# Constant products on TensorE inside the attention stage of a graph-and-feed-forward kernel

## The chip, the cores and the metric

The kernel runs on one core of a Trainium2 chip. The metric is the device time of one execution in microseconds (us); the number quoted is the median of three runs. A second source is one execution taken by the hardware profiler, from which the trace and its views come.

## The reference, cut to what matters

Four layers follow one another, each added to its input: a graph attention over 50,000 edges, a feed-forward of the tokens with the highest scores, a geometric graph layer over the same edges, and a mixture of experts. The change lies in the first layer:

```
K, V, Q = ...                                  # [N=3125, 4 heads, 64]
mod_k  = K[src] + 0.2 * rel_w[edge_type]
scores = sum(Q[dst] * mod_k, -1) / 8           # one per edge and head
w      = softmax of scores over the edges with the same dst
agg    = segment_sum(w * V[src], dst)          # [N, 4 * 64]
```

What the change adds is no part of this: its products go to places that nothing reads.

## The kernel before, in words

The edges come sorted by destination, in 416 tiles of 128 edges; the destinations lie in 25 node tiles of 125 nodes. build_attention handles four tiles in a step (U = 4, `STEPS` = 104), and eight steps make a chunk (`CS` = 8, 13 chunks), over which the running maximum of the softmax is worked out. All five engines run through the steps in a written-out order and meet at semaphores. In step `now` they do the following.

- GpSimd (POOL) gathers the keys and values of four tiles (L966), up to three steps ahead. SyncE (SP) queues one load of destination and type rows (L977) and one store of the one-hot matrices (L982).
- VectorE (DVE) runs, in this order: `make` (L1100, one-hot rows of a later step), `add(v - 1, 2)` (L1140), `modify` (L1109, keys plus relation), `add(v - 1, 3)`, `one_hot` (L1128), `multiply` (L1116, times the queries, signals `s_prod`), `add(v, 0)`, `total` (L1121, the scores, signals `s_sum`), `add(v, 1)`. Here v = now - 11: the sums of a step come eleven steps after its scores. `add(v, u)` adds tile u's products to the aggregate and signals `s_add`.
- TensorE (PE) runs `queries(now + 1)` (L1022, 12 bf16 matmuls into one of two accumulators `ps_q`), `aggregate(v, 0)` (L1042, tiles 0 and 1), `relations(now + 1)` (L1031, 12 small bf16 matmuls), `aggregate(v, 1)` (tiles 2 and 3). The product of tile u waits until `add(v, u - 2)` has freed the accumulator. A float32 product is two MATMUL instructions in the trace.
- ScalarE (ACT) weights the values (L997, L999) for the products of a later step.

At the end of a chunk there is a chain between VectorE and TensorE. In the step with k = now % 8 = 0, TensorE first turns the scores (`turn_scores`, L1048) for VectorE's `in_tile` (L1162, two scans), then `gather_ends` (L1053), `across` on VectorE, `spread_carry` (L1059), `pick`. In the step with k = 1 come `spread_drop` (L1064), `raise_top` on VectorE, `turn_top` (L1069) after the queries, and `lessen` (L1207), which ends the chain (`LESS`). All of these small results lie in one accumulator bank, `ps_c`. TensorE takes its instructions in the order in which they are written.

Of the kernel before, what the change touches and what calls it, by code (L numbers as in the profile page):

```python
# [29 lines left out]
H, HD = 4, 64  # L30
# [4 lines left out]
STEPS = T // U  # L35
# [17 lines left out]
NC = T // CT  # L53
# [823 lines left out]
def build_attention(nc, m, room):  # L877

    W = U * EP
    HW = HD + 1  # L880
    R = 3
    with ExitStack() as ctx:
# [6 lines left out]
        def part(n):  # L889
            used[0] += n  # L890
            return room[:, used[0] - n:used[0]]
# [5 lines left out]
        hot = [part(U * P).rearrange("p (u n) -> p u n", u=U) for _ in range(2)]  # L897
        msg = [part(U * H * HW).rearrange("p (u h d) -> p u h d", u=U, h=H) for _ in range(2)]
# [14 lines left out]
        ps_q = [ctx.enter_context(nc.psum_tensor(f"a_psq{b}", [EP, U, D], F32)) for b in range(2)]  # L913
        ps_r = ctx.enter_context(nc.psum_tensor("a_psr", [EP, 2 * U, HD], F32))
        ps_v = [ctx.enter_context(nc.psum_tensor(f"a_psv{b}", [P, 512], F32)) for b in range(2)]
        ps_c = ctx.enter_context(nc.psum_tensor("a_psc", [128, 512], F32))
# [9 lines left out]
        s_prod = sem("a_prod")  # L926
# [3 lines left out]
        s_mm = sem("a_mm")  # L930
        s_add = sem("a_add")
        s_scaled = sem("a_scaled")
        s_link = sem("a_link")
        s_ch = sem("a_ch")
# [4 lines left out]
        LINKS, CHAIN = 5, 18  # L939
# [4 lines left out]
        def added(s, u):  # L944
            return 1 + s * U + u
# [4 lines left out]
        def node_tiles(s, engine):  # L950
            return node_tiles_of(nc, m, s, engine)
# [60 lines left out]
        @block.tensor  # L1012
        def _(pe):
            def queries(s):
                b = s % 2
                pe.wait_ge(s_ht, s + 1)
                tiles = node_tiles(s, ENGINE.PE)
                if s >= 2:
                    pe.wait_ge(s_prod, s - 1)
                for u, j in enumerate(tiles):  # L1020
                    for k in range(3):
                        last = pe.matmul(ps_q[b][:, u, :], ht[b][0:P, u * EP:(u + 1) * EP], m.q[:, j, k, :],  # L1022
                                         start=k == 0, stop=k == 2)
                last.then_inc(s_q, 1)

            def relations(s):
                if s >= 1:
                    pe.wait_ge(s_kmod, s)
                for u in range(U):
                    for k in range(3):  # L1030
                        last = pe.matmul(ps_r[:, u, :], ht[s % 2][0:NREL, W + u * EP:W + (u + 1) * EP],  # L1031
                                         m.rel_b[:, k, :], start=k == 0, stop=k == 2)
                last.then_inc(s_rel, 1)

            def aggregate(s, half):
                b = s % 2
                if half == 0:
                    pe.wait_ge(s_hot, s + 1)
                    pe.wait_ge(s_wv, s + 1)
                for u in (2 * half, 2 * half + 1):  # L1040
                    pe.wait_ge(s_add, added(s, u) - 1)
                    pe.matmul(ps_v[u % 2][:, 0:H * HW], hot[b][:, u, :],  # L1042
                              msg[b][:, u, :, :].rearrange("p h d -> p (h d)"), start=True, stop=True
                              ).then_inc(s_mm, 1)

            def turn_scores(c):
                pe.wait_ge(s_sum, CS * (c + 1))
                pe.transpose(ps_x, sc[c % 3].rearrange("p t h -> p (t h)"), m.ident[:, :]).then_inc(s_link, 1)  # L1048

            def gather_ends(c):  # L1050
                pe.wait_ge(s_ch, CHAIN * c + ENDS)
                for side in range(2):
                    last = pe.matmul(ps_e[:, side * CT:(side + 1) * CT], ends[:, side, :], m.tsel[:, :],  # L1053
                                     start=True, stop=True)
                last.then_inc(s_link, 1)

            def spread_carry(c):
                pe.wait_ge(s_ch, CHAIN * c + RIGHT)
                pe.matmul(ps_i, m.hsel_t[:, :], carry.rearrange("h c t -> h (c t)"), start=True, stop=True  # L1059
                          ).then_inc(s_link, 1)  # L1060

            def spread_drop(c):
                pe.wait_ge(s_ch, CHAIN * c + DIAG)
                pe.matmul(ps_f, over[:, :], diag[:, :], start=True, stop=True).then_inc(s_link, 1)  # L1064

            def turn_top(c):
                pe.wait_ge(s_ch, CHAIN * c + TOP)
                pe.wait_ge(s_fac, c + 1)
                pe.transpose(ps_m, top, m.ident[:, :]).then_inc(s_link, 1)  # L1069

            queries(0)
            relations(0)
            for now in range(STEPS + LAG + 1):
                c, k, v = now // CS - 1, now % CS, now - LAG - 1
                if k == 0 and 0 <= c < NC:
                    turn_scores(c)
                if k == 1 and 0 <= c < NC:
                    spread_drop(c)
                if now + 1 < STEPS:
                    queries(now + 1)  # L1080
                if k == 0 and 0 <= c < NC:
                    gather_ends(c)
                if k == 1 and 0 <= c < NC:
                    turn_top(c)
                if v >= 0:
                    aggregate(v, 0)
                if k == 0 and 0 <= c < NC:
                    spread_carry(c)
                if now + 1 < STEPS:
                    relations(now + 1)  # L1090
                if v >= 0:
                    aggregate(v, 1)

        @block.vector
        def _(dve):
# [1714 lines left out]
def build(nc, a, out):  # L2810

    m = Memory()
    with ExitStack() as top:
        def sb(name, shape, dt=F32, to=top):
            return to.enter_context(nc.sbuf_tensor(name, shape, dt))

        def dram(name, shape, dt=F32):
            return nc.dram_tensor(name, shape, dt, kind="Internal").ap()

        m.rec_d = dram("rec_d", [TX * EP, REC])  # L2820
        m.dst_rows_d = dram("dst_rows_d", [ER_T, EP])
        m.lo_rows_d = dram("lo_rows_d", [ER_T, EP], BF16)
        m.nt_d = dram("nt_d", [T], I32)
        m.kv_d = dram("kv_d", [N, 2 * D])
        m.rows_d = dram("rows_d", [STEPS, 2 * U * EP], BF16)
        m.hot_d = dram("hot_d", [STEPS, EP, U, P])
        m.wts_d = dram("wts_d", [128, 832])
        m.h_d = dram("h_d", [N, D + 256])
        m.h2_d = dram("h2_d", [N, D])
        m.list_d = dram("list_d", [ETX * EP, 3])  # L2830
        m.x_d = dram("x_d", [N + EP, D])

        m.ident = sb("ident", [128, 128])
        m.ones = sb("ones", [128, 128])
        m.before = sb("before", [128, 128])
        m.after = sb("after", [128, 128])
        m.iota = sb("iota", [128, 128])
        m.part = sb("part", [128, 1])
        x_room = sb("x", [128, NT * D])
        m.x = x_room[0:P, :].rearrange("p (j d) -> p j d", d=D)  # L2840
        edges = top.enter_context(ExitStack())
        m.node_tile = sb("node_tile", [1, T], I32, to=edges)
        m.rec = sb("rec", [EP, TX, REC], to=edges)
        m.src = sb("src", [EP, TX], U32, to=edges)
        rows = lambda ap: ap.rearrange("(j p) d -> p j d", p=P)
        vec = lambda ap, n=P: ap.rearrange("(o d) -> o d", o=1).to_broadcast([n, ap.shape[0]])
        half = lambda ap: ap.rearrange("(k p) n -> p k n", p=128)

        build_constants(nc, m)
        agg_room = sb("agg0", [128, NT * H * (HD + 1)], to=edges)  # L2850
        m.agg = agg_room[0:P, :].rearrange("p (j h d) -> p j h d", h=H, d=HD + 1)
        m.h = agg_room[0:P, 0:NT * D].rearrange("p (j d) -> p j d", d=D)
        m.mean = sb("mean", [P, NT], to=edges)
        m.rstd = sb("rstd", [P, NT], to=edges)
        build_l0(nc, m, a, x_room, rows, vec, half)
        m.unit = sb("unit", [EP, TX, 3], to=edges)
        m.unit2 = sb("unit2", [EP, TX], to=edges)
        m.w_all = sb("w_all", [128, 832], to=edges)
        m.w_h, m.w_o, m.w_s = m.w_all[:, 0:64], m.w_all[:, 64:256], m.w_all[0:64, 768:832]
        build_dense(nc, m, a, rows, vec, half)  # L2860
        with ExitStack() as c0:
            m.agg = sb("agg", [P, NT, D], to=c0)
            build_geometric(nc, m)
        edges.close()
        build_tail(nc, m, a, out, rows)
# [27 lines left out]
```

## Time and the profile before

| | us |
|---|---|
| median of three runs | 3130.97 |
| lowest and highest run | 3125.95, 3131.48 |
| span of the profiled execution, first to last instruction | 3318.0 |
| of it: sort and projections | 0 to 760 |
| attention, without sums at first | 760 to 850 |
| attention, full steps | 850 to 1520 |
| attention, last sums | 1520 to 1585 |
| token feed-forward and other dense work | 1585 to 1960 |
| geometric layer | 1960 to 2650 |
| experts | 2650 to 3318 |

The profiled execution has no other time of its own than this span. It is 187 us longer than the median of the runs, so a duration from the trace is a duration of that slower execution. The clock that the trace shows for TensorE is the granted share of 2.4 GHz: 1.00 is 2.4 GHz and 0.50 is 1.2 GHz, and a value between them is a mean over a stretch that had both.

### The profile page before, as it was taken

What the parts mean: (1) busy time and instruction counts of PE and PEld (TensorE: products, weight loads), DVE (VectorE), ACT (ScalarE), POOL (GpSimd) and SP (SyncE); (2) the same over time, 40 slices, a digit from 0 to 9 for tenths busy, and PEclk for the clock granted to TensorE, in tenths of its full rate; (3) what the DMA queues carried; (4) which work ended last, traced back from release to release, by engine and by line L of the source; (5) the groups of instructions that cost most, each with busy time, mean ns of one, the idle gap of its engine ahead of it and who ended that gap; (6) DMA issues with size and microseconds to landing.
All of it is one profiled execution on the core that took longest, in us unless ns stands there. A gap on an engine that the chain in (4) does not pass through costs nothing. (4 is left out here: it accounts for less than half of the span.)

```text
span 3318.0 us, 46937 instructions
## 1 busy us (share of the span) xinstructions
PE 2517.3 (76%) x13339; PEld 1883.0 (57%) x13339; DVE 2245.1 (68%) x5246; ACT 1406.5 (42%) x5149; POOL 1489.7 (45%) x1404
## 2 busy tenths in 40 slices
PE   6545666534677777777369969999999879999997
PEld 3434444422444444444247746666666667799997
DVE  8655555626788888887688849999999952022221
ACT  1000000000455555557242338888888822233332
POOL 0566666625555555541000046666666304344342
PEclk9966566656788888888679979999999969999999
DMA  4222332375676767764500066666666571322223
GB/s 113 64 59 76 87 88 75 90 39 182 192 213 213 216 211 216 222 203 109 117 0 1 10 192 200 198 199 199 197 199 197 133 223 25 87 36 38 38 37 66
DMA packets 288291, 419.61 MB, mean 126 GB/s; under 512 B 118887, under 2 KB 200651, under 8 KB 287720
## 3 DMA queue, kind: packets, MB, share of 16 engines
q0 software_dynamic: 91456, 234.61, 24.9%
q1 hardware_dynamic: 167218, 180.43, 20.5%
q10 hardware_dynamic: 29366, 1.56, 0.8%
q8 instruction: 115, 1.88, 0.2%
q14 instruction: 136, 1.11, 0.1%
HBM read 358.58 MB, written 61.03 MB: 126 GB/s over the span
## 5 line engine op out<-in xcount | busy, mean ns | idle before, releaser
L1314 POOL DMA_INDIRECT g_rows<-h_d,src x416 | 455.4, 1095 | 647.9 <-POOLq L74 418.4
L966 POOL DMA_INDIRECT a_strip<-kv_d,src x416 | 403.3, 969 | 419.6 <-DVE x L1109 190.5
L326 POOL DMA_INDIRECT rec_d<-o_rec_in,o_place x392 | 399.4, 1019 | 284.4 <-DVE o_place L554 154.7
L997 ACT ACTIVATE x<-a_strip,x 128x64 f32<-128x64 f32 x1664 | 408.4, 335 | 219.7 <-PE a_psv L1042 168.0
L1042 PE MATMUL a_psv<-x 128*125 128x260 f32 x832 | 318.0, 489 | 168.2 <-issue 94.6
L410 PE MATMUL o_ps_base<-o_run,o_lo_hot_t 125*128 125x26 f32 x782 | 168.8, 369 | 208.2 <-DVE o_run L540 104.8
L1042 PEld LDWEIGHTS a_psv<-x 128*125 128x125 f32 x832 | 155.9, 224 | 258.3 <-issue 143.6
L410 PEld LDWEIGHTS o_ps_base<-o_run,o_lo_hot_t 125*128 125x128 f32 x782 | 156.9, 298 | 217.9 <-issue 109.1
L1412 PE MATMUL g_psa<-g_msg,g_hot 128*125 128x256 f32 x832 | 232.3, 403 | 58.0 <-issue 53.8
L1412 PEld LDWEIGHTS g_psa<-g_msg,g_hot 128*125 128x125 f32 x832 | 140.3, 188 | 173.9 <-issue 159.9
L1022 PE MATMUL a_psq<-q,a_ht 125*128 x1248 | 217.7, 335 | 22.1 <-DVE a_ht L1100 15.6
L1140 DVE TENSOR_TENSOR agg<-agg,a_psv 125x260 f32 x416 | 173.9, 418 | 76.9 <-DMA lo_rows_d<-o_turned_b 42.0
L2475 DVE TENSOR_TENSOR e_w1s<-e_psy,e_room 128x256 f32<-128x256 f32 x56 | 23.8, 425 | 290.4 <-PE e_psy L2678 290.4
L2569 POOL DMA_INDIRECT x_d<-e_w1s,e_listed x56 | 110.4, 1971 | 225.3 <-DVE e_w1s L2477 217.6
L2666 PE MATMUL e_psh<-e_w1s,e_h_t 128*128 128x128 f32 x1792 | 209.3, 275 | 0.0
L2678 PE MATMUL e_psy<-e_w,e_w2s 128*128 x896 | 204.3, 382 | 3.8 <-DMA e_w<-in_L_ffn_W2p 3.8
L2666 PEld LDWEIGHTS e_psh<-e_w1s,e_h_t 128*128 128x128 f32 x1792 | 204.6, 192 | 0.2
L1022 PEld LDWEIGHTS a_psq<-q,a_ht 125*128 125x128 bf16 x1248 | 144.3, 116 | 92.4 <-issue 40.9
L2678 PEld LDWEIGHTS e_psy<-e_w,e_w2s 128*128 128x128 f32 x896 | 167.2, 192 | 24.8 <-issue 4.0
L2748 ACT ACTIVATE e_w2s<-e_psh,e_b 128x128 f32<-128x128 f32 x448 | 128.5, 368 | 121.7 <-PE e_psh L2666 121.6
L1458 DVE TENSOR_TENSOR agg<-agg,g_psa 125x256 f32 x416 | 168.2, 404 | 3.3 <-PE g_psa L1412 2.1
L373 ACT ACTIVATE q<-o_qf 125x256 bf16<-125x256 f32 x75 | 31.0, 414 | 297.8 <-DVE o_qf L622 209.1
(436 smaller groups left out, 5506.2 us busy)
## 6 DMA issues: line engine op xcount, KB each, us to landing
a_row<-rows_d SPq DMA_DIRECT2D x104, 256.0 KB
hot_d<-x SPq DMA_DIRECT2D x104, 250.0 KB
g_hot<-hot_d SPq DMA_DIRECT2D x104, 250.0 KB
o_row<-dst_rows_d SPq DMA_DIRECT2D x98, 256.0 KB
o_row_lo<-lo_rows_d SPq DMA_DIRECT2D x98, 128.0 KB
e_w<-in_L_ffn_W1p SPq DMA_DIRECT2D x8, 1024.0 KB
e_w<-in_L_ffn_W2p SPq DMA_DIRECT2D x8, 1024.0 KB
a_strip<-kv_d,src POOLq DMA_INDIRECT x416
```

What stands on the lines that cost most here:

```text
L326: pool.indirect_dma_start(out=m.rec_d[:, :], out_offset=bass.IndirectOffsetOnAxis(ap=place[s % RP][:, u:u + 1], axis=0), in_=rec_in[:, U * ...
L410: last = pe.matmul(ps_base[b][:, u * NH:(u + 1) * NH], lo_hot_t[b][0:P, u, :], table, start=True, stop=True)
L966: pool.indirect_dma_start(out=strip[:, lane.start + u, place:place + 2, :].rearrange("p a d -> p (a d)"), out_offset=None, in_=m.kv_d[:, : ...
L997: act.activation(msg[b][:, u, h, 0:HD], strip[:, lane.start + u, place, h * HD:(h + 1) * HD], ACT.Copy, scale=w[:, k * U + u, h:h + 1])
L1022: last = pe.matmul(ps_q[b][:, u, :], ht[b][0:P, u * EP:(u + 1) * EP], m.q[:, j, k, :], start=k == 0, stop=k == 2)
L1042: pe.matmul(ps_v[u % 2][:, 0:H * HW], hot[b][:, u, :], msg[b][:, u, :, :].rearrange("p h d -> p (h d)"), start=True, stop=True).then_inc(s ...
L1140: dve.tensor_tensor(agg, agg, ps_v[u % 2][:, 0:H * HW], ALU.add).then_inc(s_add, 1)
L1314: pool.indirect_dma_start(out=rows[r][:, u, 64:576], out_offset=None, in_=m.h_d[:, :], in_offset=bass.IndirectOffsetOnAxis(ap=m.src[:, s * ...
L1412: last = pe.matmul(ps_a[k][:, u % 2, :], hot[s % RH][:, u, :], msg[s % RM][:, u, :], start=True, stop=True)
L1458: dve.tensor_tensor(m.agg[:, j, :], m.agg[:, j, :], ps_a[u // 2][:, u % 2, :], ALU.add).then_inc(s_sum, 1)
L2666: last = pe.matmul(ps_h[b][:, c * EP:(c + 1) * EP], own[b][:, k, c * 128:(c + 1) * 128], xt[b][:, k, :], start=k == 0, stop=k == 1)
L2678: last = pe.matmul(ps_y[b][:, 0:D], ht[b][:, c, :], w2[:, e, c, :], start=c == 0, stop=c == NF - 1)
```

## The change

A new helper makes n float32 products of the constant identity with 256 constant columns. It is called twice in a step: once before tile 2's product, into the first half of `ps_c`, in the steps with k of 2 or more; and with n = 2 before tile 3's product, into the part of `ps_q` that `multiply` of this step has read. Each call has a wait in front of it, on `LESS` of the last chunk's chain and on `s_prod` of this step. For that `aggregate` is split by tile. The five constant matrices, which had a tile each, become slices of one tile, so that 256 neighbouring columns can be named. No other instruction is changed.

```diff
-            def aggregate(s, half):
+            def aggregate(s, u):
                 b = s % 2
-                if half == 0:
+                if u == 0:
                     pe.wait_ge(s_hot, s + 1)
                     pe.wait_ge(s_wv, s + 1)
-                for u in (2 * half, 2 * half + 1):
-                    pe.wait_ge(s_add, added(s, u) - 1)
-                    pe.matmul(ps_v[u % 2][:, 0:H * HW], hot[b][:, u, :], ...
+                pe.wait_ge(s_add, added(s, u) - 1)
+                pe.matmul(ps_v[u % 2][:, 0:H * HW], hot[b][:, u, :], ...
+
+            def keep_busy(to, n):
+                for _ in range(n):
+                    pe.matmul(to, m.ident, m.shapes[:, 0:2 * 128], start=True, stop=True)
...
                 if v >= 0:
                     aggregate(v, 0)
+                    aggregate(v, 1)
                 if k == 0 and 0 <= c < NC:
                     spread_carry(c)
                 if now + 1 < STEPS:
                     relations(now + 1)
+                if k >= 2 and c < NC:
+                    if c >= 0:
+                        pe.wait_ge(s_ch, CHAIN * c + LESS)
+                    keep_busy(ps_c[:, 0:2 * 128], 1)
                 if v >= 0:
-                    aggregate(v, 1)
+                    aggregate(v, 2)
+                if now < STEPS:
+                    pe.wait_ge(s_prod, now + 1)
+                    keep_busy(ps_q[now % 2][:, 0, :], 2)
+                if v >= 0:
+                    aggregate(v, 3)
...
-        m.ident = sb("ident", [128, 128])
-        m.ones = sb("ones", [128, 128])
-        m.before = sb("before", [128, 128])
-        m.after = sb("after", [128, 128])
-        m.iota = sb("iota", [128, 128])
+        m.shapes = sb("shapes", [128, 5 * 128])
+        m.ident, m.ones, m.before, m.after, m.iota = [m.shapes[:, i * 128:(i + 1) * 128] for i in range(5)]
```

## Rows read from the trace of the kernel before

**Rows 1.** The page: the span, and TensorE's granted clock in 40 slices.

```profile
span 3318.0 us, 46937 instructions
...
PEclk9966566656788888888679979999999969999999
```

**Rows 2.** Windows: length; busy PE, PEld, DVE, ACT, POOL; clock, DMA share, GB/s.

```profile
760.00:850.00 90.00, 41.74 (x313) 28.83 (x314) 56.46 (x69) 7.21 (x29) 52.83 (x55) 0.63 0.65 197
850.00:1520.00 670.00, 492.91 (x2992) 312.08 (x2991) 571.88 (x1023) 370.51 (x1561) 350.48 (x362) 0.82 0.73 213
```

**Rows 3.** Waits of VectorE, 850 to 1520: total us, times, longest.

```profile
DVE agg L1140 <- DMA lo_rows_d<-o_turned_b: 42.0, 22, 4.7
DVE a_ht L1100 <- remote: 31.4, 25, 3.2
DVE agg L1140 <- PE a_psv L1042: 16.4, 26, 1.6
```

**Rows 4.** Timeline of one step without waits (k = 2): start, us, engine, line.

```profile
1204.40 1.21 DVE L1116 TENSOR_TENSOR x<-x,a_psq 128x1024 f32<-128x1024 f32 x1
...
1204.82 0.52 PE L1031 MATMUL a_psr<-rel_b,a_ht 64*128 64x64 bf16 x12
...
1206.01 0.70 PE L1042 MATMUL a_psv<-x 128*125 128x260 f32 x2 [0.67 <-DVE agg L1140]
...
1207.47 0.70 PE L1042 MATMUL a_psv<-x 128*125 128x260 f32 x2 [0.76 <-issue]
...
1209.19 0.41 DVE L1140 TENSOR_TENSOR agg<-agg,a_psv 125x260 f32 x1
...
1209.49 1.11 PE L1042 MATMUL a_psv<-x 128*125 128x260 f32 x4
...
1210.46 1.21 DVE L1116 TENSOR_TENSOR x<-x,a_psq 128x1024 f32<-128x1024 f32 x1
```

**Rows 5.** Timeline of the step after it (k = 3): waits in brackets.

```profile
1213.17 0.43 DVE L1140 TENSOR_TENSOR agg<-agg,a_psv 125x260 f32 x1 [1.51 <-DMA lo_rows_d<-o_turned_b]
...
1213.65 1.23 PE L1042 MATMUL a_psv<-x 128*125 128x260 f32 x2 [2.59 <-issue]
...
1216.06 0.49 DVE L1100 TENSOR_SCALAR a_ht<-a_row,part 128x1024 bf16<-128x1024 bf16 x1 [1.00 <-remote]
```

**Rows 6.** Windows before, in and after that wait.

```profile
1204.40:1210.40 6.00, 4.57 (x35) 2.87 (x33) 6.00 (x11) 4.33 (x20) 4.07 (x5) 1.00 0.82 209
1210.40:1213.40 3.00, 0.66 (x13) 0.40 (x12) 1.49 (x3) 1.85 (x9) 2.39 (x3) 1.00 0.85 277
1213.60:1220.20 6.60, 6.32 (x20) 4.02 (x20) 5.59 (x9) 3.82 (x16) 2.25 (x4) 0.50 0.54 185
```

**Rows 7.** Timeline of the end of a chunk (k = 7, 0 and 1).

```profile
1243.66 0.29 DVE L1162 COPY x<-a_psc 128x128 f32<-128x128 f32 x1 [0.51 <-issue]
...
1250.18 0.70 PE L1042 MATMUL a_psv<-x 128*125 128x260 f32 x2
...
1252.06 1.23 PE L1042 MATMUL a_psv<-x 128*125 128x260 f32 x2 [1.17 <-issue]
...
1253.72 2.74 PE L1022 MATMUL a_psq<-q,a_ht 125*128 x12
...
1256.47 1.74 PE L1042 MATMUL a_psv<-x 128*125 128x260 f32 x4
...
1257.69 0.42 DVE L1140 TENSOR_TENSOR agg<-agg,a_psv 125x260 f32 x1 [0.67 <-PE a_psv L1042]
```

**Rows 8.** Windows of the same stretch.

```profile
1247.30:1250.90 3.60, 1.81 (x18) 0.99 (x16) 3.48 (x10) 0.30 (x2) 2.86 (x3) 1.00 0.66 130
1251.10:1254.40 3.30, 2.35 (x8) 1.48 (x9) 3.27 (x11) 0.57 (x4) 0.95 (x1) 0.50 0.87 318
1254.50:1257.80 3.30, 3.30 (x15) 2.48 (x12) 2.63 (x5) 3.30 (x15) 1.65 (x2) 0.50 0.27 96
```

**Rows 9.** Timeline of another chunk's k = 0 step, clock already low there.

```profile
1192.66 2.55 PE L1042 MATMUL a_psv<-x 128*125 128x260 f32 x4
```

More of the change, by code:

```diff
@@ L1033, in relations @@
                 last.then_inc(s_rel, 1)
-            def aggregate(s, half):
+            def aggregate(s, u):
                 b = s % 2
-                if half == 0:
+                if u == 0:
                     pe.wait_ge(s_hot, s + 1)
                     pe.wait_ge(s_wv, s + 1)
-                for u in (2 * half, 2 * half + 1):
-                    pe.wait_ge(s_add, added(s, u) - 1)
-                    pe.matmul(ps_v[u % 2][:, 0:H * HW], hot[b][:, u, :],
-                              msg[b][:, u, :, :].rearrange("p h d -> p (h d)"), start=True, stop=True
-                              ).then_inc(s_mm, 1)
+                pe.wait_ge(s_add, added(s, u) - 1)
+                pe.matmul(ps_v[u % 2][:, 0:H * HW], hot[b][:, u, :],
+                          msg[b][:, u, :, :].rearrange("p h d -> p (h d)"), start=True, stop=True
+                          ).then_inc(s_mm, 1)
+            def keep_busy(to, n):
+                for _ in range(n):
+                    pe.matmul(to, m.ident, m.shapes[:, 0:2 * 128], start=True, stop=True)
             def turn_scores(c):
```

## Prediction

> **What bounds the kernel now.** I read the page first, for the span and the slices of TensorE's clock: in the attention stage it stands at 0.6 to 0.8 where the later stages have 0.9 or more [rows 1]. That looks like a loss. Whether it is one is seen from the stage itself, so I cut it into windows. In the 670 us of full steps VectorE is busy for 571.9 us, TensorE for 492.9, ScalarE and GpSimd for less, and the mean clock is 0.82 [rows 2]. VectorE is thus the engine that is nearest to bounding the stage, and the 98 us in which it waits are all that any other engine can give back.
>
> The waits of VectorE say who could [rows 3]. 42.0 us before L1140 are put down to a DMA that ran long before, so the releaser is another one; 31.4 us stand before L1100 with no releaser found; only 16.4 us, in 26 waits, are put down to a product of TensorE.
>
> Then the steps in order of time. In a step without waits (k = 2) VectorE goes from one L1116 to the next in 6.06 us and is busy in all of it [rows 4], at the clock 1.00 [rows 6]. TensorE has 1.4 us idle in such a step: 0.67 before tile 2's product and 0.76 before tile 3's, each ended by VectorE's sums, not by its own work [rows 4]. In the next step the long waits come: 1.51 us before L1140 and 1.00 before L1100 [rows 5]. What the reader is to see is the order: in the window in which the first of them falls the clock is still 1.00, and it is 0.50 only in the window behind it [rows 6]. TensorE had slowed down because it stood still; it did not stand still because it was slow.
>
> The third place is the end of a chunk [rows 7]. Here TensorE is waiting for VectorE's chain in k = 0, and the clock falls from 1.00 to 0.50 while it does so [rows 8]. The queries of k = 1 then take 2.74 us, the next two products 1.74, and VectorE waits 0.67 us for the first of them [rows 7]. This is the one wait that the trace ties to a low clock.
>
> **The change part by part.** *The products.* Two per step in 104 steps make 208; one in each step up to 111 with k of 2 or more makes 14 x 6 = 84; together 292. The trace has none of 256 constant columns; the nearest is L1042 with 260. Four of its instructions take 1.11 us and two 0.70 at the full clock [rows 4], so one more product costs 0.41 us. At the low clock 1.74 or 2.55 us for four against 1.23 for two [rows 7, 9] gives 0.51 to 1.32; as a product at half the clock must take at least twice as long, I take 0.82 of this. 292 products are 120 us of TensorE at the full clock and 239 at the low one, beside 177 us that TensorE is idle in the full steps (670 - 492.9) [rows 2].
>
> *In a step without waits.* The single product lies between L1031, which ends at 1205.34, and tile 2's product at 1206.01: 0.41 in 0.67 us. The two lie between 1206.71 and 1207.47: 0.82 in 0.76 us [rows 4]. They could make tile 3's product late by 0.06 us, or by 0.3 if the small bf16 products end later than they are recorded. Its sum is L1140 at 1209.19, 1.0 us after the product's end at 1208.17, and the queries behind it are used a whole step later. Cost 0 at the full clock, and no gain: the step is VectorE's. What hides it is that 1.0 us. At the low clock the three products take 2.5 us against 1.4 of room, and the 1.0 us covers nearly all that is left; so 0 to 0.1 us a step, and I take 0.
>
> *The added waits.* `s_prod` of this step is given by L1116, which on VectorE stands before the sum that tile 2's product has waited for already; in the first eleven steps, which have no such products, the queries that come next wait for the same count. `LESS` of the chunk is given in k = 1, before the sum that tile 3's product of that step waits for. Behind either wait stand tile 3's product, then the next step's chain products and queries; none of them is held by the wait itself. 0. Nor does the move of the five constants into one tile add an instruction. 0.
>
> *The first steps* (760 to 850), without sums: TensorE is busy for 42 of 90 us [rows 2]; 11 steps with at most three products, 0.82 each, add 27 us to it, which fit. 0.
>
> *From k = 7 into k = 0.* `turn_scores` is queued behind tile 3's product, and VectorE already waits 0.51 us for it at L1162 [rows 7]. The 0.06 us of above, or 0.16 with products of 0.46, would be added here, at 12 chunk ends: 0 to 2 us. I take 0.
>
> *From k = 0 to k = 1.* The two products stand between tile 2's product, which ends at 1250.88, and tile 3's at 1252.06: 1.17 us of room [rows 7]. The clock falls at about 1251 [rows 8], so one of the two runs at each level: 0.41 + 0.82 = 1.23, and tile 3's product is 0.06 us late. Where the clock was low already, all four instructions follow one another without a gap [rows 9], and the products make it, and what follows, 1.64 us late. Loss 0 to 1.64 x 12 = 20 us. I take a quarter of a microsecond at each end, nearer to the first row since chunk ends like that one are the more common: +3.
> The gain at the same place: with TensorE busy in the window 1251 to 1254 (2.35 of 3.30 us at the low clock now) the clock may be back before the queries of k = 1. Then up to 0.67 us goes, x 12 = 8 us. The other end is all that VectorE waits for TensorE's products, 16.4 us in 91 of 104 steps [rows 3], or 19 for all 104 (11 steps lie before 850, 2 behind 1520). I take 6, three quarters of the 8: the wait needs only 0.67 of the 1.4 us that faster queries would bring forward.
>
> *The waits of 42.0 and 31.4 us* [rows 3] stay, since they begin at the full clock [rows 6].
>
> Sum: 0 + 3 - 6 = -3 us. The profiled execution would go from 3318 to 3315. It is 187 us, 6%, longer than the median of the runs, so part of its waits may not be in the runs at all. The terms of the sum come from steps without the unexplained waits, so I carry the difference over: 3131 - 3 = 3128.
>
> **The rivals.** *The low clock is the bound.* For it: 0.82 over 670 us means that the clock is low for 36% of the stage, 241 us. Against it: the order of rows 6, and only 16.4 us of waits that name TensorE. If the products keep the clock up and those waits go, the gain is 19 us: 3112. If the 73.4 us of the unexplained waits were TensorE's slowness too, 103 us (89.8 x 104 / 91): 3028. The Trainium skill, "TensorE: Matmul & The Clock Gate", section "HAM oscillation — how this bites in real kernels", counts as the penalty half of the time at the low clock, which by its formula would be an estimated 120 us here, and by its section "What's actually happening" TensorE is slow by default and only work releases it. The trace agrees on the two levels and on the fall after a pause; it doesn't agree that the whole penalty is on the path, as VectorE fills the fast steps by itself.
>
> *The products stand in the way.* Slower: they sit in the queue ahead of tile 3's product, the next step's `spread_drop` and its queries. It decides at k = 0, once the clock is low when the first of the two starts: then 1.64 us at each of 12 ends, less the 0.67 us that a clock coming back earlier returns at some of them. All late is +20: 3151. For it: rows 9. Against it: in rows 7 there was room. The same page of the Trainium skill, in "The mechanism" of its part on packing small matmuls, says that matmuls start and end strictly in order, so nothing behind a filler can pass it; the rows here start in written order too.
>
> *More instructions, longer waits.* The unexplained waits recur every few steps, 22 and 25 times in 91 [rows 3]. If they come from the number of TensorE's instructions, 6 more beside some 32 matmuls a step lengthen them by 19%: 73.4 x 0.19 = +14 us, 3145. The trace neither shows nor excludes it; they may belong to profiled executions only.
>
> **How the numbers follow.** My forecast, VectorE fills the stage and little changes, has 0.50; the clock is the bound 0.22; the products stand in the way 0.16; more instructions 0.12. The range goes from just below the first rival's near end to the second rival's time: 3108 to 3152. Outside lie the first rival's far end and most of the way to it, 0.1, and a loss that adds up from several steps, 0.1. What this kernel's runs can tell from no change is about 0.2%, 6 us. The forecast reaches from -8 to +5 (the whole 8 of gain and no loss; 10 of loss and 5 of gain), so 0.08 of it falls under faster and none under slower; with 0.22 of the first rival that is 0.30 faster. The two slower rivals make 0.24 when I leave 0.04 of them within 6 us. The rest, 0.46, is the same.
>
> **What would show it.** In the profile after: 584 more MATMUL instructions; the mean clock of the full steps nearer to 1; VectorE's waits on L1140 and L1100 without a named product much as before; steps without waits still about 6 us; the wait before L1140 in k = 1 shorter than 0.67 us where the clock came back, and up to 2.3 where it did not. I am wrong if steps that were filled by VectorE get longer, which would mean that the products are not hidden, or if the unexplained waits shrink with the clock up, which would mean that it caused them.

## The result and the profile after

The changed kernel takes 3121.93 us (median of 10 runs, 3118.78 to 3124.55) against 3130.51 (10 runs, 3125.95 to 3134.27): 0.9973 [0.9965, 0.9981], 8.6 us less by the medians. The brackets hold the 95% interval of the ratio. Forecast were 3128 us and a range of 3108 to 3152.

The span of the profiled execution is 3121.8 us where that of before was 3318.0 [rows 1]. The runs of the two kernels differ by only 9 us, and the old span was 187 us above its own runs. I therefore profiled the kernel before once more, without an edit; its span is 3124.5. From here on "before" is that second profile. Lines shift by 13 in VectorE's code: L1116 is L1129 after, L1140 is L1153, L1162 is L1175; `aggregate`'s product is L1041, the constant products are L1047, the product of `turn_scores` is L1051.

The page of the kernel before, second profile: span, busy time of the engines, granted clock of TensorE in 40 slices.

```profile
span 3124.5 us, 46937 instructions
...
PE 2477.4 (79%) x13339; PEld 1856.3 (59%) x13339; DVE 2238.1 (72%) x5246; ACT 1406.8 (45%) x5149; POOL 1491.6 (48%) x1404
...
PEclk9966666657898988886899899999999889999998
```

The same lines of the changed kernel.

```profile
span 3121.8 us, 48105 instructions
...
PE 2565.3 (82%) x13923; PEld 1937.1 (62%) x13923; DVE 2238.5 (72%) x5246; ACT 1405.3 (45%) x5149; POOL 1487.8 (48%) x1404
...
PEclk9966566658999999996799899999999889999998
```

There are 584 more matmuls, two for each of the 292 products, and the slices from 780 to 1400 us stand at 9 where they varied between 8 and 9. Windows of the stage: first eleven steps, full steps. The columns are those of rows 2. Before:

```profile
704.00:758.40 54.40, 36.83 (x281) 24.90 (x280) 48.88 (x64) 6.63 (x29) 41.59 (x43) 0.66 0.80 254
758.40:1344.90 586.50, 458.81 (x3023) 295.06 (x3022) 570.91 (x1029) 372.17 (x1569) 353.47 (x364) 0.89 0.81 244
```

After:

```profile
707.30:762.80 55.50, 44.38 (x336) 31.97 (x336) 49.05 (x64) 6.77 (x29) 42.40 (x44) 0.88 0.81 252
762.80:1343.70 580.90, 541.73 (x3523) 366.49 (x3523) 569.65 (x1029) 372.07 (x1568) 352.78 (x363) 0.96 0.82 246
```

The clock of the full steps rises from 0.89 to 0.96, and they are 5.6 us shorter. VectorE, which filled 571 of 586.5 us before, now fills 570 of 581: what went is mostly its waiting. Its waits in the full steps (total us, times, longest), before:

```profile
DVE agg L1140 <- PE a_psv L1042: 6.9, 16, 0.7
DVE x L1162 <- PE a_psc L1048: 5.6, 11, 0.5
```

After:

```profile
DVE x L1175 <- PE a_psc L1051: 5.6, 11, 0.5
DVE agg L1153 <- PE a_psv L1041: 2.7, 4, 0.7
```

The long waits of rows 3, 42.0 and 31.4 us, are in neither. The waits for tile sums fall by 4.2 us; with 1.3 us less of VectorE's busy time (570.91 - 569.65) that is 5.5 of the 5.6. The 16 waits of before are 6 in k = 1 (3.2 us) and 10 in other steps (3.7 us, eight of them about 0.4). The ten are gone; the four that are left stand in k = 1.

Each of the 16 waits comes behind a fall of the clock. Counted in the trace's record of the granted clock, it falls from 1.00 to 0.50 24 times in the full steps of before: 11 times in k = 0, and 13 times in steps with k of 2 to 7, of which ten are followed by one of the ten waits. After, it falls 11 times, each time in k = 0.

The ten come where rows 4 to 6 led me to expect none. Windows of the kernel before over four neighbouring parts of its middle steps (k = 5 and 6):

```profile
1125.30:1130.90 5.60, 4.16 (x33) 2.55 (x32) 5.60 (x10) 3.93 (x18) 3.81 (x4) 1.00 0.89 281
1131.10:1134.70 3.60, 2.33 (x20) 1.23 (x18) 3.60 (x8) 2.07 (x10) 2.85 (x3) 1.00 0.91 249
1134.90:1138.10 3.20, 3.20 (x15) 2.41 (x15) 3.05 (x4) 3.20 (x14) 1.94 (x3) 0.50 0.90 318
1138.30:1142.80 4.50, 4.02 (x33) 2.62 (x33) 4.46 (x8) 2.35 (x11) 2.58 (x3) 1.00 0.89 266
```

Timeline of the same stretch:

```profile
1132.63 0.70 PE L1042 MATMUL a_psv<-x 128*125 128x260 f32 x2 [0.51 <-DVE agg L1140]
...
1134.09 0.70 PE L1042 MATMUL a_psv<-x 128*125 128x260 f32 x2 [0.76 <-DVE agg L1140]
...
1134.63 2.70 PE L1022 MATMUL a_psq<-q,a_ht 125*128 x12
...
1137.12 1.59 PE L1042 MATMUL a_psv<-x 128*125 128x260 f32 x4
...
1138.34 0.42 DVE L1140 TENSOR_TENSOR agg<-agg,a_psv 125x260 f32 x1 [0.39 <-PE a_psv L1042]
...
1140.82 1.61 PE L1022 MATMUL a_psq<-q,a_ht 125*128 x12
```

VectorE is busy without a break until 1134.7, and no product is late for it; TensorE's longest pause is 0.76 us. Yet the clock goes from 1.00 to 0.50. The queries then take 2.70 us instead of 1.61, the next two products 1.59 us, and VectorE waits 0.39 us: the pattern of the chunk end in rows 7, in the middle of a chunk. The same kind of step in the changed kernel:

```profile
1132.77 1.21 DVE L1129 TENSOR_TENSOR x<-x,a_psq 128x1024 f32<-128x1024 f32 x1
...
1133.79 0.70 PE L1047 MATMUL a_psc<-shapes 128*128 128x256 f32 x2
1134.38 0.70 PE L1041 MATMUL a_psv<-x 128*125 128x260 f32 x2
1134.91 1.03 PE L1047 MATMUL a_psq<-shapes 128*128 128x256 f32 x4
1135.84 0.70 PE L1041 MATMUL a_psv<-x 128*125 128x260 f32 x2
1136.38 1.75 PE L1022 MATMUL a_psq<-q,a_ht 125*128 x12
...
1138.48 1.21 DVE L1129 TENSOR_TENSOR x<-x,a_psq 128x1024 f32<-128x1024 f32 x1
```

The pauses of 0.67 and 0.76 us [rows 4] are filled, and the step has 5.71 us from one L1129 to the next, with no wait. For every k, I took the mean length of a step (from one L1116 or L1129 to the next, over the ten whole chunks of the full steps) and the mean clock in it. Worked out so from the timelines:

| k | 0 | 1 | 2 | 3 | 4 | 5 | 6 | 7 |
|---|---|---|---|---|---|---|---|---|
| before, us | 8.45 | 6.33 | 6.08 | 5.71 | 5.80 | 5.82 | 5.88 | 7.65 |
| before, clock | .61 | .93 | .98 | .95 | .94 | .92 | .93 | .97 |
| after, us | 8.45 | 6.22 | 6.08 | 5.72 | 5.71 | 5.72 | 5.71 | 7.60 |
| after, clock | .78 | .95 | 1.00 | 1.00 | 1.00 | 1.00 | 1.00 | 1.00 |

Of 0.51 us a chunk, 0.41 are gained in k = 4 to 7 and 0.11 in k = 1. At the chunk end the clock still falls, as the timeline of the changed kernel shows there (k = 0 and 1):

```profile
1103.63 0.70 PE L1041 MATMUL a_psv<-x 128*125 128x260 f32 x2
1104.17 1.49 PE L1047 MATMUL a_psq<-shapes 128*128 128x256 f32 x4
1105.49 1.23 PE L1041 MATMUL a_psv<-x 128*125 128x260 f32 x2
1107.16 1.88 PE L1022 MATMUL a_psq<-q,a_ht 125*128 x12
1108.99 1.04 PE L1041 MATMUL a_psv<-x 128*125 128x260 f32 x4
```

The two products run in 1.49 us, partly at the low clock, and the clock is back before most of the queries: 1.88 us instead of the 2.74 of rows 7. The tile products behind them take 1.04, and VectorE's sum behind those starts without a wait here.

### The profile page after: what moved, and what is told of

Same layout as the page of the kernel before. It is cut to its first block and busy times, and to the rows that moved or that the text cites. A ratio compares the mean times of both kernels' runs of the same rounds, so it can differ in the third digit from the quotient of the medians.

```text
span 3121.8 us, 48105 instructions
## 1 busy us (share of the span) xinstructions
PE 2565.3 (82%) x13923; PEld 1937.1 (62%) x13923; DVE 2238.5 (72%) x5246; ACT 1405.3 (45%) x5149; POOL 1487.8 (48%) x1404
## 5 line engine op out<-in xcount | busy, mean ns | idle before, releaser
L1041 PE MATMUL a_psv<-x 128*125 128x260 f32 x832 | 273.8, 431 | 32.6 <-DVE agg L1153 20.3
L410 PE MATMUL o_ps_base<-o_run,o_lo_hot_t 125*128 125x26 f32 x782 | 162.1, 359 | 120.5 <-DVE o_run L540 120.5
L410 PEld LDWEIGHTS o_ps_base<-o_run,o_lo_hot_t 125*128 125x128 f32 x782 | 150.3, 287 | 130.2 <-DVE o_run L540 130.2
L1041 PEld LDWEIGHTS a_psv<-x 128*125 128x125 f32 x832 | 135.5, 194 | 115.8 <-DVE agg L1153 88.6
L1022 PE MATMUL a_psq<-q,a_ht 125*128 x1248 | 178.4, 288 | 15.6 <-DVE a_ht L1113 15.6
L1153 DVE TENSOR_TENSOR agg<-agg,a_psv 125x260 f32 x416 | 172.7, 415 | 20.1 <-PE a_psv L1041 16.6
L1022 PEld LDWEIGHTS a_psq<-q,a_ht 125*128 125x128 bf16 x1248 | 123.4, 100 | 69.7 <-issue 32.1
```

The lines of the kernel that those rows point to most:

```text
L410: last = pe.matmul(ps_base[b][:, u * NH:(u + 1) * NH], lo_hot_t[b][0:P, u, :], table, start=True, stop=True)
L1041: pe.matmul(ps_v[u % 2][:, 0:H * HW], hot[b][:, u, :], msg[b][:, u, :, :].rearrange("p h d -> p (h d)"), start=True, stop=True).then_inc(s ...
L1153: dve.tensor_tensor(agg, agg, ps_v[u % 2][:, 0:H * HW], ALU.add).then_inc(s_add, 1)
```

## The experiments

A time is the median of 5 or 11 executions, except in number 1, which is one execution. Numbers 1 to 4, 5 to 8 and 9 to 12 each have their own runs of the kernel before beside them, on another chip each time: 3126.88 us, 3131.05 and 3126.62. So times are compared within such a set. All kernels do the whole computation; the constant products, more or fewer, are read by nobody. Where a difference is given from a ratio, it is what the ratio lacks to 1, times the kernel before.

**1. The kernel before, profiled again** (no edit).

> The kernel before, unchanged, profiled once more, since its first profiled execution was 187 us longer than its runs and the one of the changed kernel is not. If the unexplained waits (42.0 and 31.4 us) belonged to that one execution alone, the span is now about 3129 us, VectorE's waits in the full steps are the 0.67 us at k = 1 and the 0.5 us at k = 7 of each chunk and little else, some 13 us in all, and the mean clock of the full steps is over 0.82. If they belong to the kernel, the span is again near 3318 and the change removed them.

The execution took 3126.38 us with a span of 3124.5. Its waits, shown above, have no 42.0 and 31.4 us. Those waits and most of the 98 us in which VectorE waited [rows 2] were of that one execution. Why it was slow stays open; it was slow ahead of the attention too, where the first L1116 starts at 778.9 us against 704.0 here.

**2. Products in the first eleven steps alone.**

```diff
-                if k >= 2 and c < NC:
+                if k >= 2 and c < NC and now <= LAG:
...
-                if now < STEPS:
+                if now <= LAG:
```

> The products in the first eleven steps alone (no sums there). Theory A (the 8.6 us were won at the chunk ends, where the clock is back before the queries of k = 1): 0 us, 3130. Theory B (they were won in the first steps, whose clock was 0.63 in the first trace of before and is near 1 now): -4 to -9 us, 3122 to 3126.

3127.45 us, 1.0004 [0.9995, 1.0013]: between 1.6 us less and 4.1 more, so no gain that could be measured, and theory B is out. The clock of these steps, 0.66 before, was 0.88 and not near 1 in the trace of the change.

**3. Only the pair in k = 0 and 1, at the chunk ends.**

```diff
-                if k >= 2 and c < NC:
+                if False:
...
-                if now < STEPS:
+                if LAG < now < STEPS and k < 2:
```

> The two products in the steps with k = 0 and k = 1 alone, after the first eleven. Theory A: -5 to -8 us, 3122 to 3126, and the wait before L1140 at k = 1 gone at some seven of eleven chunk ends. Theory B: 0. Theory C (the products of the steps before hold the clock up for longer into k = 0): 0 to -2.

3127.38 us, 0.9996 [0.9987, 1.0005]: between 4 us less and 2 us more. Theory A asked for 5 to 8 us. The place that I thought of carries at most 4 us of the gain, and perhaps none.

**4. Products in the middle steps alone** (k of 2 or more, behind the first eleven).

```diff
-                if k >= 2 and c < NC:
+                if k >= 2 and c < NC and now > LAG:
...
-                if now < STEPS:
+                if LAG < now < STEPS and k >= 2:
```

> The three products in the steps with k of 2 to 7 alone, after the first eleven. Theories A and B: 0 us, since VectorE fills these steps. Theory C: -4 to -8 us, with the clock falling later in k = 0 than in the kernel before.

3122.35 us, 0.9979 [0.9970, 0.9988]: 4.5 us less by the medians, 6.6 by the ratio. Its interval and that of number 3 have only 0.9987 to 0.9988 in common. The window of its full steps:

```profile
759.70:1341.40 581.70, 533.17 (x3438) 355.28 (x3437) 569.55 (x1028) 372.08 (x1568) 354.48 (x364) 0.94 0.82 246
```

581.7 us against 580.9 for the whole change and 586.5 before. The gain of the change is that of the middle steps. Its size is what theory C forecast, but not its place: the clock of k = 0 is 0.65 against 0.61 before. What is gone are the falls of the clock in the middle steps, 13 before and none here, and the ten waits behind them; the 11 waits for tile products that are left, 3.6 us, all stand in k = 1.

**5 and 6. Only the single product, or only the pair, in these steps.** Number 5 is number 4 without the pair, number 6 is number 4 without the single product:

```diff
# 5
-                if LAG < now < STEPS and k >= 2:
+                if False:
# 6
-                if k >= 2 and c < NC and now > LAG:
+                if False:
```

> Of the products of the middle steps (k of 2 to 7) only the single one before tile 2's product. Theory D (in some of these steps the clock falls in the kernel before, and each fall makes VectorE wait 0.2 to 0.4 us for a sum and lengthens the step; the products win by preventing the fall): the clock of the steps with k of 3 to 6 rises from 0.92 to 0.95 to near 1, and -3 to -6 us, 3121 to 3124. Theory E (the added waits and the new place of tile 3's product win, not the work): 0 us, since the wait on s_prod is gone here.

> Of the products of the middle steps only the two before tile 3's product. Theory D: as with all three, -4 to -7 us, 3120 to 3123, clock 1.00 in the steps with k of 3 to 6. Theory E: the same, so this run alone doesn't tell them apart.

3130.11 us, 0.9991 [0.9982, 1.0000], and 3127.51 us, 0.9988 [0.9979, 0.9997]. In both traces the steps with k of 3 to 6 have 5.71 to 5.72 us at the clock 1.00 (over ten whole chunks), and the clock falls in k = 0 alone, so in these two executions one call of the helper a step held it. The times are less than theory D forecast (3 to 6 and 4 to 7 us): 0.9 and 3.5 us by the medians, 2.8 and 3.8 by the ratio, and the interval of number 5 reaches to no gain at all. Yet the full steps of number 5 have 579.5 us in the trace, 7 less than before. The stage ahead of the attention, up to the first L1116 or L1129, took 709.8 us in that execution against 704.0 in the one of before; no edit here touches it.

**7. All products, with 4 columns instead of 256.** Instructions, waits and order are those of the change; TensorE's work is not.

```diff
-                    pe.matmul(to, m.ident, m.shapes[:, 0:2 * 128], start=True, stop=True)
+                    pe.matmul(to[:, 0:4], m.ident, m.shapes[:, 0:4], start=True, stop=True)
```

> All products of the changed kernel with 4 columns in place of 256: the same waits, the same number of instructions and weight loads in the same places, and nearly none of the streamed work. Theory D: the clock stays as in the kernel before (full steps about 0.90) and 0 us, 3127. Theory E: -5 to -8 us as the full change.

3132.96 us, 1.0005 [0.9996, 1.0014]. Window and VectorE's waits of its full steps:

```profile
761.30:1350.60 589.30, 508.51 (x3529) 372.23 (x3527) 570.31 (x1029) 371.72 (x1567) 352.80 (x365) 0.90 0.82 243
```

```profile
DVE agg L1153 <- PE a_psv L1041: 9.0, 20, 1.1
DVE x L1175 <- PE a_psc L1051: 6.2, 11, 1.0
```

The clock is 0.90, as without products, and the waits of the middle steps are back (3.1 us): the clock falls 22 times, 11 of them in steps with k of 3 to 7. Here TensorE's pauses were filled, but with nearly no streamed work: in the step ahead of eight of these 11 falls its longest recorded pause is 0.42 us (the profile models where a matmul ends). So neither the added waits of TensorE nor the split of `aggregate` nor the number of instructions makes the gain. It comes with the work in the products: the columns that TensorE streams are what differs between this kernel and the change. The narrow products may cost a little: VectorE waits in k = 1 at all 11 chunk ends, 5.9 us, where it waited 3.2 before; the time leaves room for 4.4 us.

**8. More: one product before tile 2 and four before tile 3, in the middle steps.** Number 4 with

```diff
-                    keep_busy(ps_q[now % 2][:, 0, :], 2)
+                    keep_busy(ps_q[now % 2][:, 0, :], 4)
```

> The middle steps with one product and four, where the change has one and two. Theory D with the room read from the trace (0.76 us before tile 3's product, 0.82 of work so far, 1.64 now): tile 3's product comes 0.8 us later, its sum still has 0.2 us to spare, but turn_scores behind it comes 0.8 us later at each of 12 chunk ends, +10 us against the three-product middle: about +3, 3130. If TensorE had more room than that, still -6.

3143.55 us, 1.0041 [1.0027, 1.0055], 12.5 us more than the kernel before, where +3 was forecast. Window and waits:

```profile
758.10:1362.00 603.90, 562.35 (x3712) 423.84 (x3711) 572.05 (x1029) 371.31 (x1565) 356.87 (x365) 0.92 0.81 237
```

```profile
DVE x L1175 <- PE a_psc L1051: 16.9, 11, 1.5
DVE agg L1153 <- PE a_psv L1041: 7.4, 13, 1.3
```

The wait for `turn_scores`' product, which stands behind tile 3's, goes from 0.51 to 1.54 us at each of 11 chunk ends: 11.3 us of the 17.4 by which these full steps are longer than before, near the 10 that were forecast. It is the price of products that stand in the way, and k = 7 is the place where it is paid. With the two of the change the same wait has 5.6 us in all, as before: they cost nothing there. What didn't come is the gain: the steps with k of 5 and 6 have 5.85 and 5.88 us, as before, though at the clock 1.00, and the waits in k = 1 are 6.0 us instead of 3.2. Another 3.1 us are one wait for a gather's DMA, of this execution.

**9. The change, with `turn_scores` ahead of tile 3's product.** The wait of L1175 is the largest that the change leaves.

```diff
-                if k == 0 and 0 <= c < NC:
-                    turn_scores(c)
...
+                if k == CS - 1 and 0 <= c + 1 < NC:
+                    turn_scores(c + 1)
                 if v >= 0:
                     aggregate(v, 3)
```

> The changed kernel with turn_scores put before tile 3's product of the step with k = 7, in place of the start of the step with k = 0. VectorE's wait of 0.51 us at each of 11 chunk ends (5.6 us in the trace after) should go: 5 to 6 us below the changed kernel run beside it. If the scans are then held by something else (the one-hot rows before them, the scores' sum), less: 0 to 2 us.

3113.66 us, 0.9961 [0.9948, 0.9975]. That is 6.9 us below the changed kernel beside it (number 12), slightly more than forecast. The wait is gone from the trace, and k = 7 has 7.02 us where it had 7.60. But eight waits of 0.60 to 0.74 us for a tile's product now stand in k = 1 (6.50 us instead of 6.22): I read it as the low clock of the chunk end, felt again because the chain of k = 0 now ends earlier on VectorE; number 10 tries that.

**10. Number 9, with three constant products in k = 0 too,** where TensorE waits for VectorE's chain [rows 7, 8], into `ps_r`, ahead of `spread_carry`.

```diff
+                    if now < STEPS:
+                        pe.wait_ge(s_kmod, now + 1)
+                        keep_busy(ps_r[:, 0:U, :].rearrange("p u d -> p (u d)"), 3)
                     spread_carry(c)
```

> The same and three products more in TensorE's pause in the step with k = 0, before spread_carry, into the accumulator of the relations, which is free then. If the clock stays up through the chunk end by them, the rest of the waits at k = 1 goes (2.7 us in the trace after): 2 to 3 us below the kernel with turn_scores early. If they stand in front of spread_carry (1.77 us of room for 1.23), slower than it by up to 3 us.

3112.49 us, 0.9954 [0.9940, 0.9967]: 14.1 us less than before, the fastest of all. Its full steps:

```profile
756.10:1328.20 572.10, 537.48 (x3589) 365.39 (x3589) 569.12 (x1029) 372.12 (x1568) 353.65 (x364) 1.00 0.83 250
```

The clock is 1.00 throughout, VectorE is busy for 569 of 572 us, and no wait of it for a product of TensorE is left in the trace. That agrees with the reading of number 9, though the products are a third edit on top, and the median is only 1.2 us below number 9 where 2 to 3 were forecast; the runs of the two overlap, so this step isn't shown in the times. With 3 us of VectorE's time left idle, this is nearly all that the stage can give without taking work from VectorE. Against the change, k = 7 is 0.59 us shorter (7.01) and k = 1 0.18 (6.04), at 11 chunk ends 8.5 us, which is nearly all of the 580.9 - 572.1.

**11. Number 10 with the single product as the only one in the middle steps,** without pairs and without products in the first eleven steps.

> The same with the single product alone in the middle steps, no pairs and none in the first eleven steps. Theory D: the clock stays at 1.00 in the middle steps by the single product, so the time is that of the kernel with all products, within 2 us. If the pairs are needed beyond the clock: 2 to 4 us slower.

3115.76 us, 0.9963 [0.9950, 0.9977], 3.3 us above number 10, as forecast for pairs that are needed. But its interval overlaps that of number 10, so whether they are needed isn't settled. Its full steps have 577.4 us, with four waits of 0.67 us in k = 1, one of 2.4 us for a gather's DMA, and two falls of the clock in k = 3. One of the two, at 917.6 us, has no pause of TensorE over 0.76 us ahead of it: the single product held the clock in all of number 5's middle steps and not in all of these.

**12. The changed kernel again** (no edit), beside numbers 9 to 11.

> The changed kernel unchanged, for comparison on the same chip: 0.9973 of the kernel before, some 8 us, if the first comparison holds; the sum of the parts measured since then gives 0.9975 to 0.998.

3120.53 us, 0.9981 [0.9972, 0.9990], 6.1 us less; full steps 580.1 us, with one wait of 0.67 us in k = 1 where the first trace of the change had four. By the medians the change is worth 6 to 9 us.

## Why the prediction was right and where it was wrong

The time lies in the range, which was 44 us wide, and 6 us below the forecast. That VectorE fills the stage and little changes was right. That the forecast came so near is in part luck: its -3 us stood at the chunk ends, where no gain is shown, and the gain came from a term that was put at 0. By the prediction's own limit of 6 us the change came out faster, which it had given 0.30, most of it under its first rival.

**The step that failed** is "Cost 0 at the full clock, and no gain: the step is VectorE's." The cost was right, the gain was not 0: the middle steps alone gave 4.5 to 6.6 us (number 4), and nothing else in the change gave an amount that could be measured (numbers 2 and 3). What stood in its place: the clock also fell in steps that VectorE filled, 13 times in the second profile, made queries and tile products late, and cost VectorE some 0.4 us ten times. The shape of the error is that I looked at one fast step [rows 4] and took it for all of them. The 26 waits for a product in rows 3 were the hint: twelve chunk ends can't make 26 (ten of them stand in k = 1), and I had put only 0.67 us at each of these ends on the clock.

**The order of cause** in rows 6 (a pause, then the low clock) was read rightly, but it was that execution's. In the second profile the clock also falls without any long pause. The Trainium skill has such a case, which I passed over: "TensorE: Matmul & The Clock Gate", section "A second HAM failure mode: psum-queue depth-cycling", tells of a kernel whose clock swings because TensorE pauses briefly and often between groups of matmuls. There it comes with cycling through PSUM queues. The second profile agrees as far as the swing goes, with pauses of 0.51 and 0.76 us ahead of the fall at 1134.9. But number 7 speaks against the pauses as such: matmuls of 4 columns stood in them, and the clock fell 11 times in these steps all the same. The sentence that the wait of rows 7 is the only one tied to a low clock didn't hold either.

**The unexplained waits** "stay" in the sum, and had no part in the change. They weren't there: number 1. With the first profile alone, their absence after the change would have met the prediction's sign of being wrong (that they shrink with the clock up), and the clock would have been blamed for them. The other sign didn't come: steps that VectorE fills have the same 6.08 (k = 2) and 5.71 us. To carry the difference over to the median, not the time, was right, and it is why a profile 187 us too long did little harm.

**The chunk ends,** loss 3 and gain 6: measured together between 4 us less and 2 more (number 3). The -3 isn't contradicted and isn't shown. Its parts were both too large. Of 0.67 us at 12 ends, 8 us, the second profile has 3.2 us in 6 waits, of which four waits of 0.67 remain after (one in number 12's trace). And no wait in k = 1 of that trace is longer than these 0.67 us, where the prediction had up to 2.3, so the 1.64 us by which products were to come late don't show in it.

**Costs taken as 0** hold within what the runs can tell. The size of a product was right: 0.43 us from start to start at the full clock and 0.85 at the low one, where 0.41 and 0.82 were taken. First steps: 1.0004. Added waits and instructions: 1.0005 with narrow products. `turn_scores` behind tile 3's product: 5.6 us of waiting before and after. The room of the pair also: two products fit, four add 1.03 us at each end (16.9 - 5.6 over 11 ends).

**The rivals.** The first, the low clock as the bound, was right that a low clock costs time and much too large: the clock rose by 0.07, and the stage got 5.6 us shorter, not 19. The estimate by the formula of the Trainium skill, "TensorE: Matmul & The Clock Gate", section "HAM oscillation — how this bites in real kernels", made with the second profile (0.89 over 586.5 us is low for 22% or 129 us, and half of that 64 us), lies far above the 14.4 us by which the stage got shorter when the clock was at 1.00 in all of it (number 10), and of which only a part is the clock's. The second rival, products in the way, is real where there are more of them (number 8), not here. The third, longer waits from more instructions, asked for +14 us; number 7, with as many instructions as the change, leaves at most 4.4, and the waits that were to grow were of one execution.

**What stays open.** Why the clock falls in some of the middle steps and not in others isn't shown. The two comparisons of the change differ (8.6 and 6.1 us, with overlapping intervals). Number 5 wins 7 us in its traced stage and almost nothing in its median, and number 9 the other way round: 7 us less than number 12 in the median, 581.3 against 580.1 us in the traced stage. A trace is of one execution: the one of number 9 is the slowest of its five and has a 2.6 us wait for a gather's DMA in it, the one of number 12 is the fastest of its eleven, and the stage ahead of the attention (up to the first L1116 or L1129) took 700.9 to 709.8 us in these traces. So they show which waits go, not how much a run wins. Why VectorE's busy time fell by 1.3 us wasn't examined.

## What to carry to other kernels

Compare the span of a profiled execution with the run's times before reading its waits, and take a second profile where the two differ by several per cent. An engine that isn't the bound by busy time can still be late in single steps: take the step length for each phase of the loop over all of its repetitions, not from one clean example, and look for steps in which the clock fell. Filling TensorE's waits with work that nobody reads pays only what those late steps cost, here 0.2 to 0.3% for 292 products, and it must be streamed work, not just instructions (number 7). After that, the next wait in line (here a product queued behind another) was worth as much again and took a reordering (number 9).

## What the runs showed of the hardware

The granted clock fell from 1.00 to 0.50 in the middle of steady steps, 13 times in the full steps of one execution; ahead of the fall shown, TensorE was busy for 2.33 of 3.60 us with no pause longer than 0.76 us. With one product of 256 columns (number 5) or two (number 6) more in a middle step it stayed at 1.00 in all of these steps; in number 11, again with one, it fell in two, in one of them with no pause over 0.76 us ahead. The same number of matmuls as in the change with 4 columns each did not hold it (number 7, 0.90), though the longest recorded pause ahead of eight of its 11 falls in middle steps was 0.42 us. These 584 narrow matmuls with their weight loads cost no time that could be measured (1.0005 [0.9996, 1.0014], so 4.4 us at most).
